# Audio tower kernel on one core: separate load semaphores, bias products spread over the first unit, another order around the last attention unit, router weights read in halves

**Trace summary.** How to read it: one execution, slowest core, us unless ns; L and a number is a source line. 1 busy time by engine, 2 the same in 40 slices (tenths; PEclk the granted TensorE clock), 3 DMA queues, 4 the chain that set the end, 5 groups by cost and what they waited for, 6 DMA issues and landing times.

```text
span 283.9 us, 4953 instructions
## 1 busy us (share of the span) xinstructions
PE 234.9 (83%) x1578; PEld 131.4 (46%) x1578; DVE 163.7 (58%) x485; ACT 140.5 (49%) x341; POOL 120.4 (42%) x113
## 2 busy tenths in 40 slices
PE   0309686778899898997989996999997898999992
PEld 0208454555666666575665432534442443433330
DVE  3565748776787887656373173475635553563443
ACT  1301226455475665646365454464555455566550
POOL 3530514042443434323103274775755444565663
PEclk9999977997999999999775899999999999999998
DMA  4562121123132222111391371827365393849311
GB/s 120 124 188 75 37 85 59 46 93 106 47 87 84 90 88 76 33 59 41 84 208 32 111 159 34 203 68 177 61 151 119 85 192 87 177 94 195 73 29 29
DMA packets 18659, 27.73 MB, mean 98 GB/s; under 512 B 5058, under 2 KB 16586, under 8 KB 17610
## 3 DMA queue, kind: packets, MB, share of 16 engines
q10 hardware_dynamic: 7548, 15.87, 25.0%
q1 hardware_dynamic: 11086, 11.55, 14.1%
HBM read 25.42 MB, written 1.99 MB: 97 GB/s over the span
## 4 chain that ended last, share of the span: by engine, by line
PE 47%; DMA 15%; issue 14%; DVE 11%; ACT 6%; POOL 4%; SPq 2%; DVEq 0%; POOLq 0%; ACTq 0%
PE PD L905 14%; PE PD L919 12%; DMA rstd2d<-rstd2T 6%; ACT E L575 5%; PE PD L834 4%; DMA out<-y 4%; DVE nmax L1111 4%; PE PD L821 3%; PE PD L812 3%; DMA rbc<-rstd2d 2%; PE PD L775 2%; PE PD L858 2%; DMA b_col<-in_L_tok_b 2%; DVE ahead L1071 2%; POOL xw L414 2%
## 5 line engine op out<-in xcount | busy, mean ns | idle before, releaser
L451 POOL TENSOR_TENSOR acc<-acc,ye 128x408 f32<-128x408 f32 x52 | 54.8, 1055 | 39.0 <-DVE ye L1218 36.4
L613 ACT ACTIVATE hid<-PD,b_eff 128x816 f32<-128x816 f32 x64 | 56.7, 936 | 25.6 <-PE PD L905 25.5
L1218 DVE SCALAR_TENSOR_TENSOR ye<-PD,b_col,mb 128x408 f32<-128x408 f32 x64 | 40.7, 640 | 49.6 <-PE PD L919 48.8
L905 PE MATMUL PD<-uT,w_g 64*128 64x408 f32 x256 | 54.9, 547 | 0.0
L919 PE MATMUL PD<-hid,w_sb 128*64 128x408 f32 x256 | 51.2, 519 | 0.2 <-DVE ye L1218 0.2
L575 ACT ACTIVATE E<-PD,nmax 102x204 f32<-102x204 f32 x64 | 26.6, 428 | 32.7 <-DVE nmax L1111 32.7
L905 PEld LDWEIGHTS PD<-uT,w_g 64*128 64x128 f32 x256 | 22.7, 193 | 19.9 <-ACT hid L613 7.3
L919 PEld LDWEIGHTS PD<-hid,w_sb 128*64 128x64 f32 x256 | 15.5, 136 | 32.0 <-issue 25.7
L427 POOL TENSOR_TENSOR rstd<-veps,neg_half 102x8 f32<-102x8 f32 x8 | 13.1, 1638 | 40.3 <-DVE veps L1086 40.3
L1071 DVE SCALAR_TENSOR_TENSOR ahead<-srow,score,PD 128x256 bf16<-128x256 f32 x64 | 26.6, 474 | 5.0 <-DMA srow<-scored 4.9
L1111 DVE TENSOR_REDUCE nmax<-PD 102x4 f32<-102x816 f32 x16 | 16.1, 1008 | 15.3 <-PE PD L834 15.3
(11 more groups left out here) (147 smaller groups left out, 328.6 us busy)
## 6 DMA issues: line engine op xcount, KB each, us to landing
mb<-mixd ACTq DMA_DIRECT2D x16, 816.0 KB, 8.3
srow<-scored SPq DMA_DIRECT2D x8, 512.0 KB, 3.7
rdbc<-rdend SPq DMA_DIRECT2D x16, 102.0 KB, 2.8
rbc<-rstd2d SPq DMA_DIRECT2D x16, 102.0 KB, 2.7
X<-in_x ACTq DMA_DIRECT2D x6, 256.0 KB, 3.2
rbc<-rstdd SPq DMA_DIRECT2D x14, 102.0 KB, 2.7
out<-y SPq DMA_DIRECT2D x7, 204.0 KB
X<-in_x SPq DMA_DIRECT2D x2, 256.0 KB, 5.8
```

Source lines behind the costliest of these rows:

```text
L451: pool.tensor_tensor(acc[n % 4][:, :], H[:, n, :] if e == 0 else acc[n % 4][:, :], ye[k % 4][:, :], ALU.add)\
L613: act.activation(hid[k % 4][:, :, :], hid_ps[k % 2][:, :, 0:C], ACT.Gelu, bias=b1_eff[:, e:e + 1]).then_inc(hid_ok, 1)
L905: last = pe.matmul(hid_ps[k % 2][:, p, 0:C], w1_g[halves[p], e, :], uT[halves[p], n, :], start=True, stop=True)
L1218: dve.scalar_tensor_tensor(out=ye[k % 4][:, :], in0=y_ps[k % 2], scalar=b2_col[:, e:e + 1], in1=mb[n % MB][:, e, :], op0=ALU.add, op1=ALU. ...
```

**Old kernel.**

- time, median of 3 runs: 289.39 us (285.72 to 289.57)
- time of the profiled execution: 285.61 us
- its span: 283.9 us
- mean granted TensorE clock: 0.948 of full speed
- TensorE matmul busy: 234.9 us, 83% of the span
- VectorE (DVE) busy: 163.7 us, 58%
- ScalarE (ACT) busy: 140.5 us, 49%
- GpSimd (POOL) busy: 120.4 us, 42%
- chain that ended last: TensorE 47%, DMA 15%, issue 14%, DVE 11%, ACT 6%, POOL 4%

**Computes.**

```python
scores = einsum('bnd,d->bn', x, w) + b            # token selection
idx    = top_k(scores, 204)                        # keep 80%, sorted by score
h      = x[idx] * sigmoid(scores[idx])
z      = layernorm(h)                              # attention, one head of 64
q, k, v = z@Wq.T+bq, z@Wk.T+bk, z@Wv.T+bv          # mask: q[...,0] != 0 and k[...,0] != 0
h      = h + softmax(q@k.T / 8) @ v @ Wo.T + bo
u      = layernorm(layernorm(h)) * gamma + beta    # mixture of experts
w_full = softmax over the top 2 of (u@Wr + br), scattered to 8 experts
h      = h + sum_e (gelu(u@W1[e] + b1[e]) @ W2[e] + b2[e]) * w_full[e]
```

**Modification.**

1. `tok_in` becomes `wbc_in` and `bcol_in`: POOL's first `weigh` waits only for `tok_w`, DVE's first sum for `tok_b`. W2 gets its own semaphore `w2_in`, waited for before `hidden(0)`. `gamma`, `bo` and `br` move from `ffn_in` to `late_in`.
2. ACT issues the loads of W1 after `prepare_attn`, and `load_x(3)` after `exp_neg(2)`; its `prepare_ffn` (the scaled copy of W1) moves into stage 1.
3. TensorE's bias products are no longer ahead of `select(0)`. They stand in stage 0: experts 0 and 1 before `centre(0)`, 2 and 3 before `variance(0)`, 4 to 7 and the three small products after it.
4. `pick` has two buffers; `one_hot(u)` waits for `select(u-2)`. `var_eps(0)` goes ahead of `score_sum(3)`.
5. `turn_std2` stands after both halves of `select`.
6. `copy_v` and `row_max` are each two instructions, one a bank; `scores` and `softmax` wait for the half that they read.
7. The router of unit 0 leaves stage 7 and goes between the steps of unit 7; `project` and `values` of unit 7 go ahead of `attend(6, 0)`. `read_mix(0)` moves from ahead of `softmax(7, 0)` to behind `gelu(0)`. `inverse_std2(5)` goes ahead of `scale_out(6)`, and the normalisations of units 5 to 7 move 1 to 2 steps k earlier on each engine.
8. In the loop the router of unit n+2 moves by 4 experts on TensorE, ACT and DVE, from experts 2 to 5 of unit n to experts 6 to 9. `read_mix(n+1)` is two reads of 4 experts each (four transfers of 408 KB in all), with a semaphore for each half, behind experts 7 and 9 of unit n instead of expert 3.
9. `y` has four buffers; `copy_y(n)` waits for the store of unit n-4. SP's order is rewritten to fit.

```diff
-        def read_mix(queue, n):
+        def read_mix(queue, n, half):
             queue.wait_ge(mixd_ok, 16 * (n + 1))
             if n >= MB:
                 queue.wait_ge(ye_ok, NE * (n - MB + 1))
+            e0, e1 = half * NE // 2, (half + 1) * NE // 2
             for i, p in enumerate(halves):
-                queue.dma_start(mb[n % MB][p, :, :].rearrange("p e c -> p (e c)"),
-                                mixd[n, i * NE:(i + 1) * NE, :].rearrange("e c -> (e c)").partition_broadcast(D))\
-                    .then_inc(mb_in[n % MB], 16)
+                queue.dma_start(mb[n % MB][p, e0:e1, :].rearrange("p e c -> p (e c)"),
+                                mixd[n, i * NE + e0:i * NE + e1, :].rearrange("e c -> (e c)").partition_broadcast(D))\
+                    .then_inc(mb_in[n % MB][half], 16)
...
# SP, behind the stages
-            write_mix(0)
             write_std2(UNITS - 4)
             read_std2(UNITS - 4)
             write_den(UNITS - 2)
             read_den(UNITS - 2)
+            write_mix(0)
             write_den(UNITS - 1)
+            write_std2(UNITS - 3)
+            read_den(UNITS - 1)
+            read_std2(UNITS - 3)
             write_mix(1)
-            read_den(UNITS - 1)
-            write_std2(UNITS - 3)
-            read_std2(UNITS - 3)
...
# POOL
             scale_out(UNITS - 3)
+            inverse_std2(UNITS - 3)
             scale_out(UNITS - 2)
-            inverse_std2(UNITS - 3)
...
# ACT
             def softmax(u, pr):
-                act.wait_ge(max_ok, 2 * u + pr + 1)
...
                 for p in range(2):
+                    act.wait_ge(max_ok, 4 * u + 2 * pr + p + 1)
...
             def copy_y(n):
                 act.wait_ge(backp_ok, n + 1)
-                if n >= 2:
-                    act.wait_ge(stored[n % 2], 16 * (n // 2))
+                if n >= 4:
+                    act.wait_ge(stored[n % 4], 16 * (n // 4))
...
+            copy_mT(0)
             copy_ET(UNITS - 1, 1)
             gelu(0)
+            for half in range(2):
+                read_mix(act, 0, half)
             copy_denT(UNITS - 1)
             copy_OT(UNITS - 1)
+            copy_std2T(UNITS - 3)
...
+                if k >= 15 and k % NE == 7 and k // NE + 1 < UNITS:
+                    read_mix(act, k // NE + 1, 0)
+                if k >= 17 and k % NE == 1 and k // NE < UNITS:
+                    read_mix(act, k // NE, 1)
...
# TensorE
-            prepare_ffn()
             for s in range(UNITS):
                 select(s, 0)
+                select(s, 1)
                 if (u := unit(s, 4)) is not None:
                     turn_std2(u)
-                select(s, 1)
...
+                if s == 0:
+                    expert_bias(0, 2)
                 centre(s)
+                if s == 0:
+                    expert_bias(2, 4)
...
                 variance(s)
+                if s == 0:
+                    expert_bias(4, NE)
+                    prepare_ffn()
...
+            logits(0)
             turn_exp(UNITS - 2, 1)
-            turn_mix(0)
             turn_std2(UNITS - 4)
-            attend(UNITS - 2, 0)
             project(UNITS - 1)
             values(UNITS - 1)
+            attend(UNITS - 2, 0)
+            scores(UNITS - 1, 0)
             attend(UNITS - 2, 1)
-            scores(UNITS - 1, 0)
             turn_den(UNITS - 2)
-            logits(1)
             centre2(UNITS - 3)
             scores(UNITS - 1, 1)
             turn_exp(UNITS - 1, 0)
             variance2(UNITS - 3)
+            turn_mix(0)
             turn_exp(UNITS - 1, 1)
             hidden(0)
+            logits(1)
             attend(UNITS - 1, 0)
             attend(UNITS - 1, 1)
             turn_den(UNITS - 1)
+            turn_std2(UNITS - 3)
             hidden(1)
...
# DVE, normalisations in the loop
-                if k == 5:
+                if k == 3:
                     normalise2(UNITS - 3)
-                if k == 9:
+                if k == 7:
                     var_eps2(UNITS - 2)
-                if k == 17:
+                if k == 15:
                     normalise2(UNITS - 2)
-                if k == 21:
+                if k == 19:
                     var_eps2(UNITS - 1)
                 if k == 29:
                     normalise2(UNITS - 1)
```

More of the change, by code:

```diff
@@ L126, in audio_tower_kernel @@
         ahead = sb("ahead", [P, TU, N], bf16)
-        pick = sb("pick", [P, TU, S])
+        pick = [sb(f"pick{i}", [P, TU, S]) for i in range(2)]
         H = sb("H", [P, UNITS, C])
@@ L236, in audio_tower_kernel @@
         backp_ok, y_ok = sem("backp_ok"), sem("y_ok")
-        stored = [sem(f"stored{i}") for i in range(2)]
+        stored = [sem(f"stored{i}") for i in range(4)]
         rb0_ok = sem("rb0_ok")
@@ L375, in _ @@
             write_mix(3)
-            write_mix(4)
             write_std2(UNITS - 1)
             read_std2(UNITS - 1)
+            write_mix(4)
+            store(0)
+            store(1)
             write_mix(5)
-            for n in range(4):
-                store(n)
+            store(2)
+            store(3)
+            store(4)
             write_mix(6)
-            store(4)
+            store(5)
             write_mix(7)
-            for n in range(5, UNITS - 1):
-                store(n)
+            store(6)
             for pr, done in enumerate((y_ok, last_y_ok)):
@@ L686, in _ @@
             copy_k(UNITS - 1)
-            read_mix(act, 0)
             softmax(UNITS - 1, 0)
@@ L1017, in _ @@
                     turn_back((k - 32) // 2)
-                if n >= 5 and e == 2:
-                    turn_back(n - 1)
-                if n + 2 < UNITS and e == 2:
-                    logits(n + 2)
-                if 1 <= n and n + 1 < UNITS and e == 0:
-                    turn_mix(n + 1)
+                if k >= 40 and k % NE == 2:
+                    turn_back(k // NE - 1)
+                if k % NE == 6 and k // NE + 2 < UNITS:
+                    logits(k // NE + 2)
+                if k >= 12 and k % NE == 4 and k // NE + 1 < UNITS:
+                    turn_mix(k // NE + 1)
             second(K - 2)
```

182 lines of the change are left out of this document (89 added, 93 removed).

**Predicted.** TensorE was taken as the bound, so only its idle time and lower-clock time could be won: 2.0 + 3.5 + 4.5 + 6.2 = 16.2 us off 285.61 gives 269.4, plus half of 3.8: 271 (267 to 274), range 263 to 281.

**Outcome.** The edit saved 3.6% of the run time.

| | us |
| --- | --- |
| kernel before, beside it: median of 4 runs | 289.48 (285.72 to 291.74) |
| changed kernel: median of 4 runs | 277.81 (276.49 to 278.92) |
| ratio, 95% interval | 0.9637 [0.9532, 0.9741] |
| profiled execution, before and after | 285.61 and 277.64 |
| its span, before and after | 283.9 and 275.2 |

The forecast was 271, with a range of 263 to 281. Executions of one kernel differ by up to 10.3 us in a group of six, so one profile is not the median; the medians are taken over all executions and the ratios over the fast ones alone, which is why a ratio need not be that of the two medians. The medians are 11.7 us apart, the two profiled spans 8.7.

What follows compares the result with a forecast made beforehand.

Steps and rivals of the forecast that it cites:

- rival (a): Lower clock through the last unit and small stage gains: 275.3 us; chance 0.2.
- two signs of being wrong: DVE waiting for router weights at expert 0 of the units, or the first hidden pair starting less than 9 us earlier.
- The start: Up to the first deviation's spread: earlier scores and select(0), bias products partly hidden; gain 2.0 us, bounds 0 to 2.9.
- `select(1)` takes 1.60, or 2.99 at the lower clock: In the start: spread begins at 31.1 or 32.5 instead of 33.49; gain 1.0 to 2.4 us, 2.0 taken.
- The stages: Attention stages: halved maxima and moved turn_std2 save 0.5 us in each of 7 stages; 3.5 us, bounds 0 to 5.5.
- The last unit: attend(6,0) to third hidden: project no longer behind attend 1.6, halved maxima 0.9, clock 2.0; 4.5 us, bounds 1.5 and 7.
- half of 4.1: Last unit, transposes to third hidden: 8.81 us would take 4.7 at 2.4 GHz; half the difference taken, 2.0 us.
- The other two terms: Last unit: projection no longer behind attend(6,0), 1.6 us; halves of the maximum counted twice, 0.9 us.
- The loop: Expert loop: store wait 1.41, inverse deviation of unit 7 2.75, of unit 5 2.0; 6.2 us, bounds 1.4 and 6.8.
- three waits that were named: TensorE's loop waits: 2.65 and 2.75 us for second normalisations, 1.41 us for the router behind ACT's store wait.
- Rival (b): Halved reads do nothing: small writes land only after all outstanding router bytes, 2.65 and 2.75 us stay; 275.8 us; chance 0.13.
- Rival (d): Not faster: the first half of router weights lands late in each of 7 units, 286 us or more; chance 0.06.

Runs made afterwards that it cites:

- the kernel with the two matmuls alone: Changed kernel plus only two unused matmuls in TensorE's holes ahead of unit 6's transposes and of project(7): 276.95 us, ratio 0.9527.
- the control: The changed kernel measured again without any edit, on the same chip as the follow-up experiments: 277.65 us, ratio 0.9639.
- the kernel with three edits: Changed kernel plus read_mix(0)'s second half later, five unused matmuls ahead of select(0), two in the last unit: 266.88 us profiled, median of the others 273.05.

**Why the prediction was right, and where its sum was not.**

The sign and the range were right. The sum was 16.2 us, and the profile has 8.7. The medians are 3 us further apart than the spans, since the profiled execution of before was 3.8 us under the median shown with it, and that of after lies at its own. The likeliest case, 267 to 274, did not come; the time lies by rival (a), 275.3, the lower clock in the last unit. That it lies so near is in part luck: (a) had 12.2 us, with 2.0 for the start and 6.2 for the loop, which came as -0.8 and 1.6, and only 1.5 for the stages, which gave 4.4.

The prediction had named two signs of being wrong, and both came. The third `hidden` started 7.1 us earlier and the first 4.1, not 9, since the start lost 0.8 where 2.0 were to be gained and the last unit gave 1.1 less. And DVE waited for router weights at expert 0 of unit 0, by 1.33 us, though of no later unit. The first softmax instruction came 0.70 us behind the start of its maximum (97.65 and 98.35 us in one stage), where 0.6 was named. Store waits are gone, and one idle time over 1 us, 2.42, is left ahead of `centre2`. One figure of its start doesn't fit its own rows: 16.84 to 20.23 are 3.4 us and not 3.2; the 25.7 behind it is right.

**The start (2.0, came -0.8).** Its first half held: the one-hot was ready and `select(0)` started at 21.30, against 20.5 predicted. The step that failed is "`select(1)` takes 1.60, or 2.99 at the lower clock", with the first taken since the new order keeps TensorE busy. It was busy, and still everything from 21.3 to 36 us ran at the lower level, `centre(0)` and `variance(0)` too (1.73 and 1.55 us, 1.00 and 0.88 before), which the sum had left at their old size. From the end of `select(0)` to `select(1)` were 7.4 us, 6.0 predicted, and these two are the 1.4 between. Why the level stayed low is open: the bias products don't bring it about, and in one block ahead of `select(0)` they are followed by a `select(1)` of 1.60 us. With the clock up through `select(0)` and the variance, the start came to 35.73 and 34.34, a gain of 2.2 to 3.6.

**The stages (3.5, came 4.4).** The mechanism held. The gain of the halves at a granted clock of 1.00 is about 0.4 us a stage, 0.5 was taken. The 4.4 lie in the six intervals from `project(0)` to `project(6)`. The three first hold 3.2, where the kernel before had a granted clock of 0.86 from 34 to 70 us (the sevens of the earlier trace rows). That the whole maximum costs 6.5 us in the medians suggests that less waiting also bought clock, which no term had; this is not shown.

**The last unit (4.5, came 3.4).** The term for the clock was half of 4.1, for the 8.81 us from the transposes of unit 7 to the third `hidden`. That stretch takes 5.11 us now (145.50 to 150.61): 3.7 came. The other two terms, 1.6 and 0.9 for the order and the maxima, came as -0.3 (134.36 to 148.89 before, 130.70 to 145.50 after), since the level fell elsewhere, not in 150 to 152 us but in 132 to 138. With it up there, in the kernel with the two matmuls alone, they come as 2.1 (129.30 to 141.69), and the unit as a whole gives 5.8. So the mechanism of all three terms held. The half of 4.1 was no forecast but a mean of two cases, and 4.5 lies near 3.4 because two errors partly cancel, which is luck.

**The loop (6.2, came 1.6).** This is the largest miss. Two of the three waits that were named are gone, 2.75 and 1.41 us. The reason for the second of these was wrong: with two buffers it is gone too. The third, 2.65 us, is still there with 2.42, at the same `centre2(6)`, but from another write. The step that failed is "I take 2.0 of the 2.65": it had named that `read_mix(0)` now comes just ahead of the write of the last softmax sums, and had left 0.65 us for it. Two costs stand beside it that no term had: 1.28 us of waiting ahead of the fourth `hidden`, for ACT that had been issuing reads, and 1.6 us at the lower level behind the wait (`hidden` 3.09 for 1.64, `second` 1.71 for 1.59). 4.0 us came back with half of that read moved (0.49 us of the wait is left, and that `hidden` takes 1.64): the write stands behind four transfers and ACT's issue of them, and POOL, DVE, TensorE and ACT stand behind the write. Rival (b) is true at this one place (157.65 against 157.52 us) and false for the inverse deviation of unit 7: its write goes out at 200.79 and the read of it at 202.00, 1.2 us later, where 8.37 us were needed before. Rival (d) is false: of the units behind the first none waits at its seam, not even with both halves at once. The second buffer `pick`, the earlier normalisations and the router's move by four experts were not undone alone, so what each gives is open.

**What to carry to other kernels.**

Before work that fills a hole is called free, compare the duration of one and the same matmul behind it, not the busy share: here TensorE was busy and `select(1)` took 2.99 us instead of 1.60. A level brought up at one place can fall at the next, so follow the gain to the end of the span (2.4 us in the last unit, 1.6 of them given back in the loop). When a bulk read moves, list every small write that will then stand behind it, and follow each one to the engine that waits last; moving half of a read by three instructions was worth more (4.0 us in the profile) than the bias filler, the two more output buffers and the later second halves together. Before a buffer is bought against a wait, look at when the transfer was issued and what shared its time.

**What was not expected of the hardware.**

In the first 30 to 50 us the matmuls' durations and the page's granted clock don't agree: `select(0)` took 2.99 us, the lower level, and in one execution of the changed kernel `project(0)` at 40.53 took 0.96 us, while the windows from 34 to 58 us give 1.00. The first record of the clock in that trace stands at 55.2 us, in the changed kernel's own at 36.0, and ahead of it the profile shows 1.00. So the mean clock of an execution leaves the start out, and it doesn't order the executions: in the control 277.17 us went with 0.950 and 283.03 with 0.975. Durations of like instructions are the safer sign. In groups of six the executions of one kernel differ by 3.5 to 10.3 us, and the profiled ones have the lower level in different places; the fastest execution of the kernel with three edits, 266.88, is 6 us under its median.
